# Expert outputs weighted on chip and added onto the output rows in DRAM by the scatter

## What was changed

The weights of the two choices are written into a spare column of the normalised rows and travel with them through `slots_dram`. In the expert stage VectorE multiplies each row by its weight, and the scatter adds the row onto the token's row in `out`. The residual is stored into `out` in the first stage; GpSimd waits for these stores before the expert stage. As two rows of a token may stand in adjacent tiles, each tile's scatter waits for the landing of the tile before. The third stage and `y_dram` are gone. Rows of padding go to 256 extra rows behind the output.

```diff
             def c_normalise(n, h, p):
                 act.wait_ge(lnc_nm, n + 1)
+                act.wait_ge(t_l1, n + 1)
+                if some(16 * h):
+                    act.wait_ge(out_st[p], 16 * h)
+                act.dma_start(out[ds(n * POS, POS)].rearrange("(p t) c -> p (t c)", p=P), t_of(n)
+                              ).then_inc(out_st[p], 16)
...
             def c_weights(n, h, p):
                 dv.wait_ge(ex_ready, n + 1)
-                a = n * TILES
+                w1, w2 = (XN[k][p][:, :, P + 1:P + 2] for k in range(2))
+                if some(16 * 2 * TILES * h):
+                    dv.wait_ge(xs_done[p], 16 * 2 * TILES * h)
                 v.tensor_scalar(e1, ex, 1.0, None, ALU.add).then_inc(wt_st, 1)
                 dv.wait_ge(wt_st, 3 * n + 1)
-                v.reciprocal(wt1[:, ds(a, TILES)], e1).then_inc(wt_st, 1)
+                v.reciprocal(w1, e1.unsqueeze(2)).then_inc(wt_st, 1)
                 dv.wait_ge(wt_st, 3 * n + 2)
-                v.tensor_tensor(wt2[:, ds(a, TILES)], ex, wt1[:, ds(a, TILES)], ALU.mult).then_inc(wt_st, 1)
+                v.tensor_tensor(w2, ex.unsqueeze(2), w1, ALU.mult).then_inc(wt_st, 1)
...
-                v.tensor_tensor(YS[p], tiles(PY[p], SUB), bc(B2C[p], SUB, 1), ALU.add).then_inc(y_ready, 1)
+                v.tensor_tensor(YB[p], tiles(PY[p], SUB), bc(B2C[p], SUB, 1), ALU.add).then_inc(yb_ready, 1)
+                dv.wait_ge(yb_ready, t + 1)
+                dv.wait_ge(xs_in[q], 16 * (r + 1))
+                v.tensor_tensor(YS[p], YB[p], XS[q][:, :, P + 1:P + 2].broadcast_to([P, SUB, P]), ALU.mult
+                                ).then_inc(y_ready, 1)
...
                     pool.wait_ge(pos_ready, n + 1)
                     pool.wait_ge(tid_ready, n + 1)
                     pool.wait_ge(xn2_ready, n + 1)
+                    pool.wait_ge(wt_st, 3 * n + 3)
                     apart(pool)
...
-            bound = pool.to_reg(2 * TOKENS - 1)
+            bound = pool.to_reg(TOKENS + SLOTS - 1)
+            for p in range(2):
+                pool.wait_ge(out_st[p], 16 * IMAGES // 2)
 
             def write_back(ahead):
                 t, r, q = ahead(0)
                 pool.wait_ge(xs_in[q], 16 * (r + 1))
                 pool.wait_ge(y_ready, t + 1)
+                before = 16 * SUB * (r + (q > 0))
+                if some(before):
+                    pool.wait_ge(y_done[(q - 1) % RING], before)
                 apart(pool)
                 for j in range(SUB):
-                    g.indirect_dma_start(y_dram,
+                    g.indirect_dma_start(out,
                                          bass.IndirectOffsetOnAxis(ap=XS[q][:, j, P:P + 1].bitcast(U32), axis=0),
-                                         YS[q % 2][:, j, :], None, bounds_check=bound, oob_is_err=False
+                                         YS[q % 2][:, j, :], None, bounds_check=bound, oob_is_err=True,
+                                         compute_op=ALU.add
                                          ).then_inc(y_done[q], 16)
```

More of the change, by code:

```diff
@@ L42 @@
 RING = 8
-Y_RING = 4
 FFN_TILES = (2 * TOKENS + EXPERTS * (SLOTS - 1)) // SLOTS
@@ L47 @@
 ARENA = 17408
-PAD_DEST = 4 * TOKENS
 GN_EPS = LN_EPS = 1e-5
@@ L79, in build @@
         slots_dram = nc.dram_tensor("slots_dram", (EXPERTS * REGION + SLOTS, ROW), F32, kind="Internal").ap()
-        y_dram = nc.dram_tensor("y_dram", (2 * TOKENS, P), F32, kind="Internal").ap()
         ccol, cwidth = columns(CONSTS)
@@ L92, in build @@
         t_all = sb("t_all", [IMAGES * POS])
-        wt1 = sb("wt1", [IMAGES * TILES])
-        wt2 = sb("wt2", [IMAGES * TILES])
         wkc = sb("wkc", [3 * P])
@@ L106, in build @@
         p_half = sb("p_half", [16])
-        tids = sb("tids", [TILES], I32)
+        tid_pad = sb("tid_pad", [TILES + SUB], I32)
+        tids = tid_pad[:, 0:TILES]
         base = sb("base", [EXPERTS])
@@ L174, in build @@
         H = [tiles(cut(CHUNKS * SLOTS), CHUNKS) for _ in range(2)]
+        YB = [tiles(cut(SLOTS), SUB) for _ in range(2)]
         YS = [tiles(cut(SLOTS), SUB) for _ in range(2)]
         XS = [tiles(cut(SUB * ROW), SUB) for _ in range(RING)]
-        Y1 = [tiles(cut(POS), TILES) for _ in range(Y_RING)]
-        Y2 = [tiles(cut(POS), TILES) for _ in range(Y_RING)]
-        OT = [tiles(H[p].rearrange("p c s -> p (c s)")[:, 0:POS], TILES) for p in range(2)]
         PA = psum[:, 0:2, :].rearrange("p b f -> p (b f)")
@@ L238, in build @@
             sem(n) for n in "tab_ready w1_ready w2_ready px xt_ready h_psum h_ready y_psum".split())
-        y_ready, o_half, o_ready = (
-            sem(n) for n in "y_ready o_half o_ready".split())
+        yb_ready, y_ready, t_done = (
+            sem(n) for n in "yb_ready y_ready t_done".split())
         x_in = [sem(f"x_in{i}") for i in range(2)]
@@ L245, in build @@
         y_done = [sem(f"y_done{i}") for i in range(RING)]
-        yl_in = [sem(f"yl_in{i}") for i in range(Y_RING)]
         out_st = [sem(f"out_st{i}") for i in range(2)]
@@ L301, in _ @@
             sp.dma_start(t_of(0), xt[0]).then_inc(t_in[0], 16)
-            sp.dma_start(tids[:, :], tid).then_inc(tid_in, 16)
+            sp.dma_start(tid_pad[:, :], tid).then_inc(tid_in, 16)
             sp.dma_start(w1_all[:, :, :], w1).then_inc(ffn_in, 16)
@@ L348, in _ @@
                 sp.wait_ge(y_done[q], 16 * SUB * len(range(q, FFN_TILES, RING)))
[L350 to L361, removed]
             for p in range(2):
@@ L861, in _ @@
             tile_turns(act, tile)
[L864 to L873, removed]
         @block.vector
@@ L895, in _ @@
                     v.memset(buf[:, :, P:ROW], 0.0)
-            chain(v.memset(pad[:, :, P:P + 1].bitcast(U32), PAD_DEST))
+            dv.wait_ge(tid_in, 16)
+            chain(v.tensor_copy(pad[:, :, P:P + 1].bitcast(I32), tid_pad[:, TILES:TILES + SUB].unsqueeze(2)))
             dv.wait_ge(const_in, 16)
@@ L938, in second_block @@
                 dv.wait_ge(prep_p, 2)
-                dv.wait_ge(tid_in, 16)
                 dv.drain().then_inc(prepped, 1)
@@ L1108, in c_norm_shift @@
                 for k in range(2):
-                    last = v.tensor_scalar(XN[k][p][:, :, P:P + 1].bitcast(I32), tids[:, :].unsqueeze(2),
-                                           float(k * TOKENS), None, ALU.add)
+                    last = v.tensor_copy(XN[k][p][:, :, P:P + 1].bitcast(I32), tids.unsqueeze(2))
                 last.then_inc(tid_ready, 1)
@@ L1295, in _ @@
             tile_turns(dv, tile)
[L1298 to L1317, removed]
         @block.gpsimd
@@ L1463 @@
         "b2": np.ascontiguousarray(rows(L1_ffn_b2).reshape(P, EXPERTS, P)),
-        "tid": (TILES * np.arange(P)[:, None] + np.arange(TILES)[None, :] - POS).astype(np.int32),
+        "tid": np.concatenate([TILES * np.arange(P)[:, None] + np.arange(TILES)[None, :] - POS,
+                               TOKENS + SUB * np.arange(P)[:, None] + np.arange(SUB)[None, :]], axis=1).astype(np.int32),
     }
@@ L1469 @@
            for k, a in arrays.items()]
-    out = nc.dram_tensor("out_dram", (IMAGES, P, POS), F32, kind="ExternalOutput").ap()
+    out = nc.dram_tensor("out_dram", (TOKENS + SLOTS, P), F32, kind="ExternalOutput").ap()
     build(nc, *aps, out)
     r = run_bass_kernel_spmd(nc, [{f"in_{k}": a for k, a in arrays.items()}], core_ids=[0])
-    tokens = r.results[0]["out_dram"].reshape(IMAGES, P, TILES, P)
+    tokens = r.results[0]["out_dram"][0:TOKENS].reshape(IMAGES, P, TILES, P)
     return np.ascontiguousarray(tokens.transpose(0, 3, 2, 1)).reshape(IMAGES, P, 32, 32)
```

## What the kernel has to compute

```python
logits = xt @ Wr + br
top_p, top_idx = top_k(softmax(logits), 2)
weights = top_p / top_p.sum(axis=-1, keepdims=True)
xn = (xt - mu) * rsqrt(var + LN_EPS)
xe = xn[None] * ln_g[:, None] + ln_b[:, None]          # one version per expert
h = gelu(einsum('end,edh->enh', xe, W1) + b1[:, None])
y = einsum('enh,ehd->end', h, W2) + b2[:, None]
out = t + (weights[:, :, None] * selected(y, top_idx)).sum(axis=1)
```

## Baseline

| what | value |
|---|---|
| median of 3 runs | 1284.13 us |
| profiled execution, its span | 1286.8 us, 1285.0 us |
| PE, DVE, ACT, POOL busy | 1054.2, 744.5, 686.9, 660.0 us |
| write-backs into `y_dram` (L1411) | x270, mean 995 ns on POOL, 2.3 us from issue to landing |
| loads from `slots_dram` | x135, 132 KB, 2.1 us from issue to landing |
| stores into `out_dram` | x16, 512 KB, 5.1 us from issue to landing |
| combine on DVE, one image (L1304, L1309) | 2.19 us and 2.19 us |

### Profiler output for the unedited kernel

The page is one execution under the profiler, slowest core; times in us unless marked ns, Lnnn a source line. Parts: engine busy times, 40 slices in busy tenths (PEclk is TensorE's granted clock), DMA queues, the critical chain, the costliest instruction groups (busy, mean ns, idle before and its releaser), DMA issues.

```text
span 1285.0 us, 26854 instructions
## 1 busy us (share of the span) xinstructions
PE 1054.2 (82%) x6730; PEld 918.3 (71%) x6730; DVE 744.5 (58%) x2904; ACT 686.9 (53%) x2013; POOL 660.0 (51%) x612
## 2 busy tenths in 40 slices
PE   4688898888898898987566999999999999999100
PEld 2467777777676776775456999999999999999000
DVE  5357877767777776776442444444444444444588
ACT  1257767657677666675324555555555555555000
POOL 0012566667666666686673555555555555555100
PEclk9999999889999998998757999999999999999655
DMA  6000121022211121011122222222222222221695
GB/s 270 33 33 34 49 65 58 32 68 67 67 58 61 60 64 42 32 37 33 38 79 75 74 68 71 72 69 73 70 70 73 65 73 68 72 69 52 242 326 218
DMA packets 50019, 102.16 MB, mean 80 GB/s; under 512 B 12412, under 2 KB 30854, under 8 KB 49696
## 3 DMA queue, kind: packets, MB, share of 16 engines
q1 hardware_dynamic: 30816, 58.95, 14.8%
q0 software_dynamic: 16832, 34.12, 7.9%
q10 hardware_dynamic: 2304, 8.39, 1.6%
HBM read 57.72 MB, written 44.60 MB: 80 GB/s over the span
## 4 chain that ended last, share of the span: by engine, by line
PE 61%; issue 11%; DVE 9%; POOL 8%; DMA 3%; ACT 3%; DVEq 1%; POOLq 0%; SPq 0%; ACTq 0%
PE psum L369 57%; POOL slots_dram L1368 6%; PE psum L372 4%; ACT arena L649 3%; DMA out_dram<-arena 3%; POOL arena L1329 1%; DVE arena L1304 1%; DVE arena L1014 1%; DVE arena L1309 1%; DVE arena L1043 1%; DVE arena L974 1%; DVE arena L1019 0%; DMA arena<-y_dram 0%; DVE arena L1074 0%; DVE arena L987 0%
## 5 line engine op out<-in xcount | busy, mean ns | idle before, releaser
L369 PE MATMUL psum<-arena 128*128 128x128 f32 (+2 forms) x4264 | 664.0, 307 | 13.4 <-DVE arena L988 8.4
L369 PEld LDWEIGHTS psum<-arena 128*128 128x128 f32 x4264 | 607.8, 196 | 53.8 <-DVE arena L988 11.6
L649 ACT ACTIVATE arena<-psum 128x128 f32<-128x128 f32 (+4 forms) x647 | 272.6, 455 | 411.9 <-PE psum L372 293.1
L1411 POOL DMA_INDIRECT y_dram<-arena x270 | 268.7, 995 | 247.3 <-DVE arena L1282 187.6
L1368 POOL DMA_INDIRECT slots_dram<-xn,pos x256 | 257.8, 1007 | 78.6 <-issue 78.3
L649 ACT ACTIVATE arena<-psum,arena 128x256 f32<-128x256 f32 x540 | 237.8, 474 | 3.8 <-PE psum L369 2.1
L1329 POOL TENSOR_TENSOR arena<-arena,m_half 128x1 f32<-128x1 f32 (+2 forms) x48 | 96.6, 2013 | 127.2 <-DVE arena L962 94.4
L1282 DVE TENSOR_TENSOR arena<-psum,arena 128x256 f32<-128x256 f32 x135 | 57.3, 425 | 156.6 <-PE psum L369 156.6
L1262 DVE COPY arena<-w_all 128x512 f32 x135 | 73.9, 547 | 91.7 <-ACT arena L649 76.0
L372 PE MATMUL psum<-cst,arena 128*128 128x128 f32 x526 | 90.2, 279 | 40.8 <-ACT arena L649 23.8
L369 PE MATMUL psum<-wkc,arena 128*128 128x256 f32 (+1 forms) x512 | 111.7, 352 | 0.0
(11 more groups left out here) (141 smaller groups left out, 944.5 us busy)
## 6 DMA issues: line engine op xcount, KB each, us to landing
arena<-slots_dram SPq DMA_DIRECT2D x135, 132.0 KB, 2.1
arena<-y_dram SPq DMA_DIRECT2D x32, 512.0 KB, 5.6
arena<-in_x SPq DMA_DIRECT2D x16, 512.0 KB, 4.3
t_all<-in_xt SPq DMA_DIRECT2D x16, 512.0 KB
out_dram<-arena ACTq DMA_DIRECT2D x16, 512.0 KB, 5.1
y_dram<-arena POOLq DMA_INDIRECT x270, 2.3
w_all<-in_w SPq DMA_DIRECT2D x2, 2048.0 KB, 13.4
slots_dram<-xn,pos POOLq DMA_INDIRECT x256
```

What stands on the lines that cost most here:

```text
L369: return nc.tensor.matmul(o, lhsT, rhs, start=start, stop=stop)
L649: return nc.scalar.activation(o, i, f, **kw)
L1411: g.indirect_dma_start(y_dram, bass.IndirectOffsetOnAxis(ap=XS[q][:, j, P:P + 1].bitcast(U32), axis=0), YS[q % 2][:, j, :], None, bounds_c ...
```

## Expected

It took VectorE's stall in the first stage and, in the expert stage, the wait for each landing over TensorE's 3.73 us a tile as the bounds: 1284 - 87 + 85 + 105 = 1387 us, range 1295 to 1490.

## Measured

Change in run time: +29.4%.

The kernel became slower: 1663.2 us, median of 3 runs (1657.33 to 1663.98), against 1284.13 us. The ratio is 1.2941, with a 95% interval of 1.2884 to 1.2997. The profiled execution took 1657.33 us, its span is 1655.5 us.

The account below looks back on a forecast made before the run.

Parts of the forecast that it names:

- the side: Whole kernel: slower, chance 0.91; faster by over 0.5% 0.07, within 0.5% 0.02.
- both prices: First stage: VectorE's stall behind GpSimd's scatters, +85 us; expert stage: each tile waiting for the landing before, +105 us.
- What the change saves: End of the kernel: the read of y_dram, the combine and its stores go, about 87 us.
- the mechanism: First stage: scatters wait for weights, VectorE for powers behind six scatters, 8.5 to 11 us in about 13 turns.
- the absorption: First stage: VectorE's idle time later in the turn takes up perhaps a third, leaving 6.5 us, in sum +85 us.
- the circle: Expert stage: first issue, second issue, landing, next tile's issue; 0.8 us a tile over TensorE's 3.73 us, times 135, +105 us.
- the strongest way to the other side: Expert stage: adding lands like plain writing, +15 us; first stage: all but some 30 us of stall hidden; about 1242 us.

## Afterwards

### Why the prediction missed: the side was right, both prices were too low

It forecast 1387 us and 1295 to 1490 us; the kernel took 1663.2 us, against 1284.13 us before.

**The main cause.** In the expert stage each tile's adding scatter waits until that of the tile before has landed. With the wait, all that an addition takes stands on the path: a tile took 6.07 us, and 818.4 us went by from the first write-back to the last landing, against 3.72 us and 502.0 us before. That is +316.4 of the +370.5 us of the profiled span. With the addition kept, but on rows that need no wait, a tile took 3.76 us; with the wait kept, but a plain write, 4.46 us. So neither part explains it by itself. The rest is the longer first stage, +138.8 us, less the 84.7 us saved at the end. Either price alone outweighs that saving: with neither the addition nor the wait for the tile before the kernel took 1344.72 us, and with the expert stage as changed, but no wait of the first stage's scatters for the weights, 1520.79 us, where the kernel before took 1278.98 us.

**What the change saves: right.** The prediction took off 87 us for the loads, the combine and the stores of the end. Before, 87.7 us passed after the last landing, after the change 3.0 us: -84.7 us.

**The first stage: the mechanism was right, the absorption was not.** In that stage GpSimd scatters the normalised rows, and behind six of these scatters in its order stand two powers that VectorE needs. The prediction said that the scatters would wait for the weights, that VectorE would then stand still behind them for 8.5 to 11 us in some 13 turns, and that idle time later in the turn would take up a third, which left +85 us. VectorE's waits for the two powers measured 126.0 us in 14 turns (up to 10.7 us each) and 11.5 us, 9.8 us a turn, so the stall itself was forecast well. These waits were 134.3 us longer than before, and the first write-back of the expert stage came 138.8 us later, at 834.1 us. With the weights in buffers of their own, and no wait of the scatters for them, it came at 700.1 us, 4.8 us later than before. The step that failed is the third taken off for idle time: about 134 us were left, and not 85. VectorE's other long waits in that stage, for TensorE and ScalarE, changed little: 35.5 to 30.8, 14.6 to 14.6, 13.5 to 13.3 and 11.2 to 11.2 us. By the program's order each of them is an answer to a step that VectorE itself took earlier in the same turn, so when VectorE is late, the work that it waits for is late as well. That explanation is read from the kernel and the sizes of the waits; no run tested it by itself.

**The expert stage: three terms of the circle were mis-sized.** The prediction had the right circle (first issue, second issue, its landing, next tile's first issue) and made it about 4.5 us a tile, +105 us; the runs showed 6.07 us.
- GpSimd's issue was taken as before, 1.3 us from the first to the second of a tile. An addition holds GpSimd for 1.55 to 1.6 us, and the second issue starts 1.85 us after the first in the tiles at the end of the stage: +0.55 us.
- From issue to landing, 0.9 us was added to 2.1 to 2.4 us. It became 3.3 us: +0.3 us over the 3.0 us that the 4.5 us go by. The closeness is partly luck: the 0.9 us were chosen within a bound of 2.1 us for reading the destination, and 0.57 us of the 1.0 us that the runs showed are the longer issue.
- From the landing to GpSimd's next issue, 0.2 us was taken, for the end of the wait alone. It is 0.89 us: +0.7 us. A number like it stood in the trace of before and was passed over: VectorE's bias addition ended at 1183.30 us, and the issue that waited for it began at 1184.11 us, 0.81 us later. The line of that bias addition, in the timeline before:

```profile
1182.88 0.42 DVE L1282 TENSOR_TENSOR arena<-psum,arena 128x256 f32<-128x256 f32 x1 [1.17 <-PE psum L369]
```

The prediction took 0.8 us a tile over TensorE's pace (4.5 - 3.73 = 0.77, times 135 about 105 us) and the runs showed 6.07 - 3.72 = 2.35 us, times 134 intervals 315 us. The loop is the path of the whole stage, so each missed tenth counted 134 times.

The Trainium skill ("DMA: Bandwidth & Descriptors", section "Anatomy of one DMA — SWDGE (gpsimd) path") gives a DMA issued by GpSimd a fixed cost of about 2.0 us. The traces agree roughly for the plain write, with 2.3 us from issue to landing; for the adding one it is 3.3 us, and there the measurement decides.

**The way to a faster kernel.** As the strongest way to the other side the prediction named an addition that lands as fast as a plain write, and a stall of the first stage hidden but for 30 us. Neither came about: the landing took 1.0 us longer, and hardly any of the stall was hidden.

### What to carry to other kernels

When a new wait makes each round depend on the landing of the round before, write the whole circle down from rows of the trace: the issues, the way to the landing, and also the time from the event to the next issue. Only that sum, against the pace that bounds the loop now, tells what the wait costs. When an engine that ran ahead is made to wait for one behind it, look at what stands next in its program order: if the other engine needs that, the lead turns into a stall in every round, and idle time that is itself an answer to the stalled engine can hardly take it up: here the four longest such waits gave back 4.9 us of 134.3 us.

The wait of a tile's additions for those of the tile before can't simply be dropped where two addends share a row. The Trainium skill ("DMA: Bandwidth & Descriptors", section "Rules for kernel authors") says that an accumulating DMA reads its destination and writes it later, that another DMA's write that lands in between is lost, and that one has to wait for the earlier DMA's semaphore. No run here can show a lost addition, since every adding run either waited or had a row for each addend.

### What the runs showed of the hardware that was not expected

- An indirect write of 128 rows of 512 bytes held GpSimd for 0.98 us (median) as a plain write and for 1.55 to 1.58 us (medians of the runs that add) as an addition, with the same target and rows. With it go 112 more packets for each write-back in GpSimd's DMA queue. Landing came 3.3 us instead of 2.3 us after the start of the issue, so some 0.6 us of the 1.0 us are the longer issue.
- Between an event and the start of the GpSimd DMA that waited for it lay 0.8 to 0.9 us in the three places read: 0.81 us after a VectorE result before the change, 0.83 us after the weights in the first stage (474.92 to 475.75 us), 0.89 us after a landing in the expert stage.
